# Recurrent delta-rule attention in front of a mixture of experts: the tile-sized products of neighbouring head groups put in one run, projections made two steps ahead

## The diff under test

In the body of step n TensorE now does the second update of step n - 1, the attention product of step n and the first update of step n in one run, then the scores of step n + 1 and the second numerators of step n. The values of step n + 1 and its first numerators follow, and then the queries and keys of step n + 2. `update` raises its semaphore twice, after the fourth head and after the other three, and the first update waits for VectorE to have taken the second update of the step before out of the chain banks. The output projections of a half go to `bank_s` and `bank_v` in turn. The second segment has two tiles for its deltas. ScalarE, VectorE and GpSimd follow the new order. The core of the diff, mostly the added lines of the bodies of ScalarE, VectorE and TensorE (in this order):

```diff
+        def exponentials(n):
+            act.wait_ge(s["s_shifted"], n + 1)
+            nc.scalar.activation(sm[:, :, :], sm[:, :, :], ACT.Exp, scale=KSCALE
+                                 ).then_inc(s["s_exp"], 1)
+        def probabilities(n):
+            act.wait_ge(s["pt_mm"], n + 1)
+            nc.scalar.activation(pt[:, :, :, :].rearrange("p j s q -> p (j s q)"),
+                                 bank_s[:, :], ACT.Copy).then_inc(s["pt_ready"], 1)
...
         def body(blk, first, last):
             for g in range(NG):
                 n = blk * NG + g
...
+                one, two = n + 1 < NT, n + 2 < NT
+                read_out(n, 1)
+                if one:
+                    exponentials(n + 1)
                 if first and g + 2 < NG:
                     split_hi(g + 2, 0)
...
+                if one:
                     for h in range(2):
...
+                        key_rows(n, h)
                 if first and g + 2 < NG:
                     split_hi(g + 2, 1)
...
+                if one:
+                    for seg in range(2):
+                        values(n + 1, seg)
                 if g == 2 and not last:
                     act.wait_ge(s["v_mm"], 2 * (n + 2))
                     xt_hi_part(blk + 2)
...
+                if one:
+                    read_out(n + 1, 0)
+                if two:
+                    queries(n + 2, 0)
+                if g == 1 and not last:
+                    x_turn(blk + 2)
+                if g == 3 and not first and not last:
+                    side_x1t(blk)
+                if two:
+                    queries(n + 2, 1)
+                if n == NT - 2:
+                    shared_silu(0, 0)
+                if g == 3 and not first and not last:
+                    logits_exp(blk)
+                if n == NT - 2:
+                    side_x1t(blk)
+                    logits_exp(blk)
+                if one:
+                    probabilities(n + 1)
+                if n:
+                    attended(n)
+                if two:
                     for h in range(2):
...
+        def state_last(n, seg):
+            g = n % NG
+            dve.wait_ge(s["upd_mm"], changed_by(n, seg) - 1)
             for b in range(B):
                 m = mem[:, HG * g + H3:HG * g + HG, b, :]
                 got = change(b, H3).unsqueeze(1)
                     ins = nc.vector.tensor_tensor(m, m, got, ALU.subtract)
             ins.then_inc(s["mem3_ready"], 1)
...
+        def state(n, seg):
+            g = n % NG
+            dve.wait_ge(s["upd_mm"], changed_by(n, seg))
             for b in range(B):
                 m = mem[:, HG * g:HG * g + H3, b, :]
                 got = (chain_k, chain_q)[b][:, 0:H3 * ZC].rearrange("p (j z) -> p j z", j=H3)
                     ins = nc.vector.tensor_tensor(m, m, got, ALU.subtract)
             ins.then_inc(s["mem_ready"], 1)
...
+        def attended(n, seg):
             dve.wait_ge(s["av_mm"], n + 1)
...
         def body(blk, first, last):
             for g in range(NG):
                 n = blk * NG + g
...
+                one, two = n + 1 < NT, n + 2 < NT
+                if one:
+                    sigma_k(n + 1, 0)
+                if 1 <= n <= FINAL:
+                    state_last(n - 1, 1)
+                    state(n - 1, 1)
+                state_last(n, 0)
+                state(n, 0)
+                if one:
+                    sigma_k(n + 1, 1)
+                    masked(n + 1)
+                inverse(n, 1)
+                delta(n, 1, [H3])
+                attended(n, 0)
+                if n >= 2:
+                    out_add(2 * n - 4, bank_s)
+                delta(n, 1, [0])
+                attended(n, 1)
+                delta(n, 1, [1, 2])
+                if g == 0 and blk > 1:
+                    gate_scores(blk - 1)
                 if g == 1 and blk > 1:
                     gate_best(blk - 1)
                 if g == 2 and blk > 1:
                     gate_weights(blk - 1)
...
+                if g == 1 and not last:
+                    x_newton(blk + 2, 0, NEWTONS)
+                if g == 3 and not first and not last:
+                    x1_newton(blk, 1, 2)
                 if last:
...
+                    earliest((1, 1, 0, 0)[g])
+                if one:
+                    sums(n + 1)
+                if g == 2 and not last:
+                    xt_lo_part(blk + 2)
                 if first and g + 2 < NG:
                     split_lo(g + 2, 0)
...
+                    split_lo(g + 2, 1)
+                if g == 1 and not last:
                     x_apply()
...
+                if g == 3 and not first and not last:
                     x1_apply(blk)
                 if g == 0 and blk > 1:
                     gate_group_sums(blk - 1)
                 if g == 1 and blk > 1:
...
+                    gate_top(blk - 1)
                 if last:
                     earliest((1, 0, 0, 0)[g])
...
+                if g == 2 and not first:
+                    x1_stats(blk)
+                if one:
+                    inverse(n + 1, 0)
+                    delta(n + 1, 0, [H3])
+                    delta(n + 1, 0, [0, 1, 2])
+                if two:
+                    sigma_q(n + 2, 0)
                 if g == 0 and blk > 1:
                     gate_groups(blk - 1)
+                if g == 1 and blk > 1:
+                    gate_picks(blk - 1)
+                if g == 2 and blk > 1:
+                    picks(blk - 1, bank_s)
+                if n >= 2 and one:
+                    out_add(2 * n - 3)
+                if two:
+                    sigma_q(n + 2, 1)
+                if first and g + 2 < NG:
+                    split_lo(g + 2, 2)
+                if g == 0 and not last:
+                    x_stats(blk + 2)
...
+        def change_products(n, seg, j):
+            for turn in range(2):
+                for b in range(B):
+                    part = ROWS[b if turn == 0 else 1 - b]
+                    ins = mm(change(b, j)[part, :], ksig[ROWS[b], j, seg, part],
+                             delta_tile(n, seg)[ROWS[b], j, :], start=True, stop=True)
+            return ins
         def update(n, seg):
             if has_delta(n, seg):
                 pe.wait_ge(s["am_ready"], read(n, seg))
             else:
                 pe.wait_ge(s["vb_ready"], 2 * n + seg + 1)
...
+            after = n + 1 if seg else n
+            if seg and after >= NG:
+                pe.wait_ge(s["dl_ready"], deltas(after, 0))
+                pe.wait_ge(s["am_ready"], read(after, 0))
+            pe.wait_ge(s["ksig_ready"], 2 * after + 2)
+            pe.wait_ge(s["pt_ready"], after + 1)
+            if seg == 0 and 1 <= n <= FINAL:
+                pe.wait_ge(s["mem3_ready"], changed(n - 1, 1))
+            change_products(n, seg, H3).then_inc(s["upd_mm"], 1)
+            if seg == 0 and 1 <= n <= FINAL:
+                pe.wait_ge(s["mem_ready"], changed(n - 1, 1))
+            for j in range(H3):
+                ins = change_products(n, seg, j)
+            ins.then_inc(s["upd_mm"], 1)
+        def attend(n):
+            pe.wait_ge(s["pt_ready"], n + 1)
+            pe.wait_ge(s["vo_ready"], 2 * n + 2)
+            if n:
+                pe.wait_ge(s["att_ready"], 2 * n)
             else:
...
+                pe.wait_ge(s["v_ready"], 2)
             for j in range(HG):
                 for seg in range(2):
...
         def body(blk, first, last):
             for g in range(NG):
                 n = blk * NG + g
...
+                g1, g2 = (g + 1) % NG, (g + 2) % NG
+                one, two = n + 1 < NT, n + 2 < NT
+                if one:
+                    if 1 <= n <= FINAL:
+                        update(n - 1, 1)
+                    attend(n)
+                    update(n, 0)
+                    scores(n + 1)
+                else:
+                    update(n, 0)
+                    pe.wait_ge(s["mem3_ready"], changed(n, 0))
+                    project_out(2 * n - 4, bank_s)
+                    attend(n)
+                numerators(n, g, 1)
+                if one:
+                    if n >= 2:
+                        pe.wait_ge(s["s_masked"], n + 2)
+                        project_out(2 * n - 4, bank_s)
+                    for h in range(2):
+                        key_transposes(n, h)
                     if first and g + 1 < NG:
...
+                        pe.wait_ge(s["w_lo_done"], 3 * (g + 2))
+                    for seg in range(2):
+                        pe.wait_ge(s["att_summed"], 2 * n + seg + 1)
+                        project_v(seg, g1)
+                    attended_transposes(n, 0)
+                    numerators(n + 1, g1, 0)
+                if g == 2 and not last:
+                    pe.wait_ge(s["xt_lo_ready"], blk + 2)
+                if two:
+                    if first and g + 2 < NG:
+                        pe.wait_ge(s["w_lo_done"], 3 * (g + 2) + 1)
+                    pe.wait_ge(s["ksig_ready"], 2 * (n + 1) + 1)
```

(158 more changed lines are left out.)

346 lines of the change are left out of this document (110 added, 236 removed).

## The program it belongs to

```python
def step(carry, seg):                      # for each segment of 64 tokens
    mem, z = carry
    qq, kk, vv = seg
    sigma_q = elu(qq) + 1.0
    att_dot = softmax(where(causal_mask, qq @ kk.T / scale, -inf)) @ vv
    att_mem = sigma_q @ mem / (sigma_q @ z)
    sigma_k = elu(kk) + 1.0
    delta = vv - sigma_k @ mem / (sigma_k @ z)
    mem_new = mem + sigma_k.T @ delta
    z_new = z + sigma_k.sum(tokens)
    att = beta * att_mem + (1.0 - beta) * att_dot
    out = att @ Wo
    return (mem_new, z_new), out
```

## The kernel as it stood

| | before |
|---|---|
| median of 3 runs | 1598.94 us (1598.25 to 1601.49) |
| profiled execution | 1600.75 us, span 1599.0 us |
| TensorE busy | 1561.4 us (98%) |
| TensorE weight loads | 1387.6 us (87%) |
| VectorE busy | 1137.8 us (71%) |
| ScalarE busy | 953.0 us (60%) |
| GpSimd busy | 745.6 us (47%) |
| granted TensorE clock, mean of the run | 0.993 |

### One profiled run, no edit

One profiled execution on the slowest core, in us unless ns is written; L12 is line 12 of the kernel. 1 busy time (PEld: TensorE's weight loads), 2 busy tenths in 40 slices (PEclk: granted clock), 3 DMA queues, 4 the chain that ended last, 5 costly groups with the idle time before them and its releaser, 6 DMA issues. The chain is left out here.

```text
span 1599.0 us, 48701 instructions
## 1 busy us (share of the span) xinstructions
PE 1561.4 (98%) x19560; PEld 1387.6 (87%) x19560; DVE 1137.8 (71%) x3539; ACT 953.0 (60%) x2085; POOL 745.6 (47%) x707
## 2 busy tenths in 40 slices
PE   8899999999999999999999999999999999998898
PEld 7789999999999999999999999999999998976555
DVE  6857677777767677676777677677777777778543
ACT  6756666566656666566665666566665666663231
POOL 5545444444445445454445444454444444452351
PEclk9999999999999999999999999999999999999899
DMA  7433434344343433434343443434343443659847
GB/s 259 138 112 115 132 108 129 120 126 130 113 139 103 135 111 125 125 123 140 101 148 94 136 122 112 141 108 140 105 144 103 128 130 103 196 200 272 244 82 236
DMA packets 106241, 220.98 MB, mean 138 GB/s; under 512 B 22289, under 2 KB 72865, under 8 KB 88993
## 3 DMA queue, kind: packets, MB, share of 16 engines
q0 software_dynamic: 21936, 140.00, 27.4%
q1 hardware_dynamic: 84048, 77.86, 16.5%
q10 hardware_dynamic: 32, 0.01, 0.0%
HBM read 193.44 MB, written 24.37 MB: 136 GB/s over the span
## 5 line engine op out<-in xcount | busy, mean ns | idle before, releaser
L748 POOL TENSOR_TENSOR att_lo<-expert_place,att_hi 128x512 fp32r<-128x512 f32 x128 | 164.7, 1303 | 240.2 <-ACT expert_place L955 240.2
L698 POOL TENSOR_TENSOR step_place<-step_place 128x512 f32<-128x512 f32 x128 | 164.3, 1284 | 217.9 <-PE bank_s L1820 131.0
L937 ACT ACTIVATE step_place<-chain_q,step_place 128x128 f32<-128x128 f32 x372 | 109.8, 369 | 217.5 <-DVE step_place L1218 215.6
L1733 PE MATMUL bank_p<-xt_hi,w_hi 128*128 128x256 f32 x1024 | 218.7, 295 | 1.7 <-ACT step_place L920 0.9
L1733 PE MATMUL bank_p<-xt_hi,w_lo 128*128 128x256 f32 x1024 | 205.7, 282 | 0.0
L1733 PE MATMUL bank_p<-xt_lo,w_hi 128*128 128x256 f32 x1024 | 205.2, 282 | 0.0
L758 POOL DMA_DIRECT2D wo<-wo_parts x124 | 72.1, 581 | 258.8 <-PE bank_v L1876 253.4
L1876 PE MATMUL bank_v<-wo,att_hi 128*128 128x256 f32 x992 | 189.7, 289 | 0.0
L1733 PEld LDWEIGHTS bank_p<-xt_hi,w_hi 128*128 128x128 f32 x1024 | 157.4, 190 | 23.7 <-issue 22.3
L1733 PEld LDWEIGHTS bank_p<-xt_hi,w_lo 128*128 128x128 f32 x1024 | 158.7, 191 | 0.0
L1876 PEld LDWEIGHTS bank_v<-wo,att_hi 128*128 128x128 f32 x992 | 153.4, 191 | 5.7 <-issue 5.7
(11 more groups left out here) (267 smaller groups left out, 4390.2 us busy)
## 6 DMA issues: line engine op xcount, KB each, us to landing
wo<-wo_parts POOLq DMA_DIRECT2D x124, 1024.0 KB, 5.2
step_place<-beta_all SPq DMA_DIRECT2D x64, 256.0 KB, 3.4
expert_place<-in_L_ffn_w_dram SPq DMA_DIRECT2D x24, 512.0 KB, 7.2
expert_rows<-rows_place SPq DMA_DIRECT2D x136, 32.0 KB, 2.7
turned<-in_L_attn_x_dram SPq DMA_DIRECT2D x16, 256.0 KB, 3.9
rows_place<-in_L_attn_x_dram SPq DMA_DIRECT2D x256, 16.0 KB, 3.1
expert_sums<-rows_place SPq DMA_DIRECT2D x256, 16.0 KB, 2.7
x_normed_t<-turned SPq DMA_DIRECT2D x16, 256.0 KB, 2.0
```

The source lines that it names most:

```text
L698: nc.gpsimd.tensor_tensor(dl[seg][:, :, 0:DK], val[:, seg, :, :], beta_rows[:, :, :], ALU.mult).then_inc(s["vb_ready"], 1)
L748: nc.gpsimd.tensor_tensor(lo, copy, hi.bitcast(fp32), ALU.subtract).then_inc(s["att_split"], 1)
L937: ins = nc.scalar.activation(to[:, j, :], t[:, at:at + DK], ACT.Copy, scale=rd[:, seg, r:r + 1])
L1733: ins = mm(out, w[:, g, m, c, col], x[:, c, :, :], start=i == 0, stop=i == len(parts) - 1)
```

## Timing with the edit

Change in run time: +12.9%.

The kernel with the change took 1804.48 us (1800.4 to 1809.25, four runs), beside 1600.1 us before in the same comparison: 1.1286 times as long, 95% interval 1.1266 to 1.1307. It is 204 us slower.

A forecast was written before the change was run, and what follows sets the result against it. The prediction took TensorE to bound the kernel. Some 62 us of new waits in the run against 19 us saved on tile switches made about 42 us slower: 1640 us, between 1575 and 1664, with a chance of 0.63 for slower.

The forecast's parts named there:

- TensorE bounds the kernel: Whole kernel: TensorE busy 98% of the span, about 22 us a step, so only its work or new waits move the time.
- One switch of tile sizes less: TensorE, each step: one switch into 64x64 tiles and back goes, saving 0.2 to 0.35 us a step, 19 us overall.
- One new wait of some 1 us a step inside the run: First update waits for VectorE's subtraction of the previous one: some 0.8 us plus 0.1 to 0.3 us a step, 62 us.
- The sum: Whole kernel: 62 us of new waits against 19 us saved, about 42 us slower.

## Looking back

### Why the prediction missed by a factor of five

The prediction said slower, 1640 us, with at most 1664; it was slower, by 204 us instead of 42. Its steps:

- TensorE bounds the kernel, and only its own work or a new wait of it moves the time. This held: TensorE's idle time grew from 38 to 184 us with the same products. Its busy time grew too, by 53 us, a part of it at the lower clock that followed most of the longest waits.
- One switch of tile sizes less, 0.2 to 0.35 us a step. The size was about right: the waits of four steps sum to some 13.4 us, and the steps grew by 11.7, so 0.3 to 0.4 us a step was saved. That it was the switch, and not some other change of neighbours, no run shows by itself.
- One new wait of some 1 us a step inside the run, as the first update needs VectorE to have subtracted the one before. The size was right: 3.7 us in four steps, 0.9 a step. The reason, that VectorE comes late because the keys' feature map stands ahead of the subtraction, was half of it: with the subtraction put ahead of that map the kernel took 1769.83 us, 35 us less, and the first update still lasted 1.54 us against 0.94 for its products. Even then the round trip through VectorE was some 0.2 us longer than the attention product that should hide it.
- The sum stopped there, and this is the step that failed: it took every other hand-over to be hidden, as before. A term of 2.4 us a step was missing: the waits at the tail of the step, where TensorE transposes the probabilities and the attended rows and makes the logits (8.7 us in four steps), and the slower keys after the longest of them (1.0).

**The main cause** of the slowdown is that missing term, 9.7 of the 13.4 us of waits in four steps. The change puts the next step's first numerators ahead of the queries two steps ahead, so that inverses, delta, read-out, the queries' copies and maps and the output sum must pass through VectorE and ScalarE while TensorE has some 4.5 us of work, and then TensorE stands at transposes that need the banks free. The delta at the head of that chain is late: it needs the values that GpSimd makes, which wait in GpSimd's line behind the scaling of the probabilities, and VectorE's inverses wait behind side work (the statistics of the second norm, the choice of the top experts) that GpSimd's operations hold up. Shown by runs: with GpSimd's four value operations of a step a quarter as wide, and nothing else moved, the kernel took 1718.51 instead of 1804.48 us, so three quarters of their width cost 86 of the 204 us; the waits of tail and keys fell from 9.7 to 4.0 us in four steps, while those of the run did not fall. In full work, with only the order of GpSimd's values and VectorE's side work changed, it took 1744.62 us, 60 us less. Neither order could be judged alone: the side work moved alone gave 1779.08 us, and the values moved alone 1809.94 us, as they then collided with VectorE's Newton steps (small operations of the first norm).

The wait in the run is the second cause, and it adds up: with both these orders changed and the subtraction ahead of the keys' map as well, the kernel took 1712.12 us, 92 us off. What stays open is the other 112 us. In the trace of that run four steps still take 95.05 us against 89.6, 76 us from the fifth scores to the last; left there are the round trip of the state, the waits of the attended rows for the output sum and those of the input's transposes for the first norm. The rest lies at the ends, on which the prediction had no term either: the kernel after is 17 us slower in its first four steps (107.4 against 90.6) and 15 us behind the last scores (184.9 against 169.9), and the ends of that run are much the same. What is left in the steps and at the ends was only read from the traces, not tried.

In hindsight the page of before held the warning: VectorE and GpSimd were busy for much of the time, and a full TensorE hid both. Following the chain from the first numerators, as the prediction did for the run alone, through every engine's order would have set 4.5 us of cover against inverses, delta, read-out and the queries' copies. By the trace of before these come to an estimated 4.8 us (0.3, 0.35, 1.3 and six operations at 0.48), with nothing left for delay.

### What to carry to other kernels

Where an engine is full and the others are hidden behind it, a new order must be costed at every hand-over: list what stands between producer and consumer in each engine's order, side work too, and compare it with the work that covers it. Two engines that hold each other up make orders interact, so a move that does nothing alone may still be half of the cure: the values moved alone brought nothing, and with the side work moved too they took off 35 us more than the side work alone. Read such runs step by step, not by the total. A shared bank that was free for long can become a wait when its next user is moved close; here this is read from the waits alone, as no run gave the transposes a bank of their own.

### What the runs showed of the hardware

A small operation of VectorE, in the norms, on two columns took 0.17 us, or 1.2 us when it ran into one of GpSimd's on 512 columns: it ended just as GpSimd's did (819.25 + 1.20 against 819.24 + 1.19, in us from the start). With GpSimd's operations cut to 128 columns (0.46 to 0.53 us on average) the same kind of operation took 0.17 to 0.37 us. The Trainium skill, "SBUF — State Buffer", section "SBUF: two separate sides", describes one pair of ports that VectorE and GpSimd share as an exclusive lock, held for a whole instruction, with the loser fully blocked; the traces agree, with these numbers. Two small operations of the first norm's Newton steps, which took 1.15 and 1.09 us when GpSimd's values were moved beside them and 0.16 us elsewhere, agree too: they read two operands from SBUF, which the section counts among the operations that need the shared pair.

After most of the longest waits TensorE's granted clock fell. Windows of the kernel after, in the third step of a block, behind TensorE's wait of 2.8 us for the gate's picks and in the projection of the keys that follows (stretch and its length, PE, PEld, DVE, ACT and POOL busy, then the clock, the share of DMA and GB/s):

```profile
926.00:930.00 4.00, 3.93 (x20) 3.72 (x21) 1.63 (x6) 3.12 (x7) 1.59 (x2) 0.59 0.55 215
930.00:935.00 5.00, 4.78 (x112) 4.23 (x112) 2.42 (x7) 3.06 (x6) 0.97 (x1) 0.99 0.01 3
```

A mean of 0.59 of full speed is mostly the lower of the two levels, 1.2 instead of 2.4 GHz. The keys' products took 4.23 us in that step where they take 3.04 elsewhere, so the wait was followed by another 1.2 us of loss. It was not always so: of 13 such waits of 2.8 us in the run, ten were followed by keys of 4.1 to 4.5 us and three by keys of 3.04, and no run shows what decides it. The mean granted clock was 0.973 after and 0.993 before, and 0.987 with GpSimd's values cut.
